# A DLRM tower: feature rows of 28 words, paired evictions, interleaved hi and lo matmuls, and a last tile in thirds

**Profile.** The page is one execution under the profiler, slowest core; times in us unless marked ns, Lnnn a source line. Parts: engine busy times, 40 slices in busy tenths (PEclk is TensorE's granted clock), DMA queues, the critical chain, the costliest instruction groups (busy, mean ns, idle before and its releaser), DMA issues.

```text
span 120.5 us, 3424 instructions
## 1 busy us (share of the span) xinstructions
PE 100.6 (84%) x1484; PEld 82.8 (69%) x1484; DVE 67.6 (56%) x130; ACT 67.7 (56%) x84; POOL 68.5 (57%) x64
## 2 busy tenths in 40 slices
PE   4939999968999499999899596559999889587990
PEld 4827787647868287886687475449887779486970
DVE  5399989696999919898986002500462502051032
ACT  4066669999899995999997330310717062003100
POOL 3778778877778777877879777767700000000000
PEclk9995899999999999999999999999999999999999
DMA  1899999999997764120110121212200000000000
GB/s 56 256 377 392 373 379 311 247 326 404 383 308 260 284 243 151 44 49 22 44 44 22 50 64 49 64 50 60 54 27 5 0 5 0 5 5 0 0 0 1
DMA packets 7148, 16.32 MB, mean 135 GB/s; under 512 B 1662, under 2 KB 2430, under 8 KB 7134
## 3 DMA queue, kind: packets, MB, share of 16 engines
q1 hardware_dynamic: 5342, 12.44, 30.5%
q0 software_dynamic: 1792, 3.67, 10.3%
HBM read 16.11 MB, written 0.00 MB: 134 GB/s over the span
## 4 chain that ended last, share of the span: by engine, by line
PE 50%; POOL 22%; issue 14%; DMA 7%; ACT 3%; DVE 2%; DVEq 0%
POOL rows L218 22%; PE GP L423 10%; PE PM L392 6%; PE PL L451 6%; PE PM L396 5%; DMA rows<-in_tbl,idx 5%; PE PM L464 5%; PE TP L407 4%; PE PL L396 4%; PE TP L451 2%; PE PL L392 2%; PE PL L446 2%; DMA idx<-in_ids 2%; PE TP L464 1%; PE PM L433 1%
## 5 line engine op out<-in xcount | busy, mean ns | idle before, releaser
L218 POOL DMA_INDIRECT rows<-in_tbl,idx x56 | 67.6, 1208 | 18.0 <-issue 16.8
L363 DVE TENSOR_SCALAR hot<-idp,key 128x512 fp32r<-128x512 int32 x89 | 37.4, 484 | 7.9 <-PE PM L396 3.3
L234 ACT ACTIVATE ET<-TP 128x512 f32<-128x512 f32 (+1 forms) x16 | 16.7, 1045 | 8.7 <-PE TP L407 8.7
L326 DVE STREAM_TRANSPOSE G<-GP 128x864 f32<-128x864 f32 x4 | 4.3, 1082 | 27.5 <-PE GP L423 27.5
L423 PE MATMUL GP<-ET 128*27 128x27 f32 x1024 | 12.8, 193 | 6.1 <-issue 5.8
L234 ACT ACTIVATE hi<-raw 128x1024 fp32r<-128x1024 f32 (+1 forms) x12 | 14.1, 1171 | 5.4 <-DMA raw<-in_tbl 5.4
L423 PEld LDWEIGHTS GP<-ET 128*27 128x27 f32 x1024 | 10.8, 104 | 9.0 <-issue 8.3
L351 DVE TENSOR_TENSOR lo<-raw,hi 128x1024 fp32r<-128x1024 f32 (+1 forms) x12 | 15.9, 1327 | 1.2 <-ACT hi L234 1.2
L392 PE MATMUL PL<-hot,hi 128*128 128x512 f32 x52 | 14.1, 413 | 2.4 <-ACT hi L234 2.1
L392 PE MATMUL PM<-hot,hi 128*128 128x512 f32 x54 | 14.1, 403 | 0.1
L396 PE MATMUL PL<-hot,lo 128*128 128x512 f32 x52 | 14.0, 417 | 0.0
(11 more groups left out here) (38 smaller groups left out, 85.3 us busy)
## 6 DMA issues: line engine op xcount, KB each, us to landing
raw<-in_tbl SPq DMA_DIRECT2D x7, 512.0 KB, 8.5
raw<-in_tbl SPq DMA_DIRECT2D x5, 640.0 KB, 4.7
idp<-in_ids_picked SPq DMA_DIRECT2D x12, 256.0 KB, 6.8
rows<-in_tbl,idx POOLq DMA_INDIRECT x56, 4.2
wp<-in_w_pairs SPq DMA_DIRECT2D x1, 702.0 KB
wd<-in_w_dense SPq DMA_DIRECT2D x1, 512.0 KB, 8.1
w2s<-in_W_top SPq DMA_DIRECT2D x1, 512.0 KB, 10.1
xT<-in_x_t SPq DMA_DIRECT2D x1, 256.0 KB, 7.3
```

The source lines that it names most:

```text
L218: pool.indirect_dma_start(out=rows[:, t, k, :], out_offset=None, in_=tables[f], in_offset=bass.IndirectOffsetOnAxis(ap=idx[:, t, f:f + 1], ...
L234: return nc.scalar.activation(dst, src, ACT.Copy)
L363: nc.vector.tensor_scalar(hot[:, q % RING, :], idp[:, j % BUF, :, :].rearrange("k t p -> k (t p)"), key[:, kind(j), c:c + 1], None, ALU.is ...
```

**Starting point.**

| what | value |
|---|---|
| time, median of 3 runs (lowest to highest) | 122.43 us (121.82 to 124.16) |
| profiled execution: time, span | 122.33 us, 120.5 us |
| PE, PEld, DVE, ACT, POOL busy | 100.6, 82.8, 67.6, 67.7, 68.5 us |
| look-up matmuls, `hi` and `lo`: first start, last end | 8.12 us, about 67.5 us |
| products (1024 matmul instructions): first start, last end | 68.7 us, about 106.7 us |
| 16 evictions TP to ET, 12 evictions PL or PM to ET, 1 copy xT to ET | 16.7, 13.7, 1.2 us of ACT |
| one-hot blocks and `lo` on DVE | 37.4 and 15.9 us |
| chain that ended last: PE, POOL, issue, DMA | 50%, 22%, 14%, 7% |

**Reference program.**

```python
# 512 samples, 26 embedding tables (12 of them with 1000 or 1250 rows), rows of 128 floats
e = jnp.stack([tbl_f[ids[:, f]] for f in range(26)], axis=1)          # (512, 26, 128)
sd = jnp.einsum('bfd,bd->bf', e, x)                                  # x: dense features (512, 128)
ss = jnp.einsum('bfd,bgd->bfg', e, e)
z = jnp.concatenate([x, sd, ss[:, iu, ju]], axis=1)                  # iu, ju: pairs above the diagonal
h = jnp.concatenate([z, x], axis=1)                                  # 607 features
h = jnp.maximum(h @ W_top1 + b_top1, 0.0)                            # 512
h = jnp.maximum(h @ W_top2 + b_top2, 0.0)                            # 256
y = h @ W_top3
```

**Patch.**

- `ET` is [P, 512, 28], sample by sample, with the feature innermost. Dense features are no longer copied from `xT`: they are loaded once more as rows (`xr`) and transposed as a 15th slot, so a tile has banks of 4, 4, 4 and 3 slots where it had 4, 4, 4 and 2. An eviction from TP writes 4 (or 3) neighbouring words for each sample, in the order sample, feature.
- Looked-up features are evicted in groups of tables, [0], [1, 2], [3, 4], ... [11]: seven evictions for twelve tables, five of 128x1024 with two neighbouring words. The banks rotate over three places of two banks (both GP tensors and `L`), and the two memsets of GP are gone.
- Within a table each block's `hi` matmul is followed by its `lo` matmul on the same one-hot block. `lo` is made in three pieces, between one-hot blocks of the table before; `hi` and `lo` have three buffers, the one-hot ring 14 (it was 12). Table 0 is loaded on ScalarE's queue and its `hi` made in two halves.
- Row buffers hold two tiles instead of four, with a wait of GpSimd for the tile two before.
- Products of a tile run without transposes or layers in between; layers follow a fixed order, with all of the third tile's first layer ahead of the last products, and its second layer right behind them.
- The last tile's swap, transposes, first-layer matmuls and ReLU go in pieces, and its second bias comes by a matmul.

```diff
-        ET = sb("ET", [P, T, SLOT, P // SLOT, NF])
+        ET = sb("ET", [P, NT, EW])
-            copy(ET[:, t, :, :, fs[0]:fs[-1] + 1].rearrange("d r q f -> d f q r"),
-                 TP[i % 2][:, 0:len(fs), :].rearrange("d f (q r) -> d f q r", r=SLOT)).then_inc(s_et, 1)
+                copy(ET[:, P * t:P * (t + 1), fs[0]:fs[-1] + 1],
+                     TP[k % 2][:, 0:len(fs), :].rearrange("d f p -> d p f")).then_inc(s_et, 1)
...
-            def picked(j):
-                act.wait_ge(s_used, used(j + 1))
-                copy(ET[:, :, :, :, NGA + 1 + j].rearrange("d t r q -> d t q r"),
-                     PB[j % 2][:, :].rearrange("d (t q r) -> d t q r", t=T, r=SLOT)).then_inc(s_pc, 1)
+            def picked(g):
+                js = GROUPS[g]
+                act.wait_ge(s_used, used(js[-1] + 1))
+                first = NGA + 1 + js[0]
+                copy(ET[:, :, first:first + len(js)],
+                     place(g)[:, 0:512 * len(js)].rearrange("d (k n) -> d n k", k=len(js))).then_inc(s_pc, 1)
...
+            load_table(act, 0)
             split_hi(0)
             one_hot(0)
+            split_hi(1)
             for j in range(NP):
+                if j + 2 < NP:
+                    split_hi(j + 2)
                 if j + 1 < NP:
-                    split_hi(j + 1)
                     one_hot(j + 1)
...
             def swap(t):   # vector
+                turned(1, 22)
+                turned(22, NF)
+                circular(0, 1)
+                turned(NF, 31)
+                turned(31, ROWS)
+                circular(1, 3)
+                circular(2, 4)
...
             def one_hot(j):   # vector
                     nc.vector.tensor_scalar(hot[:, q % RING, :], ..., ALU.is_equal).then_inc(s_hot[1], 1)
+                    made += 1
+                    if 1 <= j < NP - 1 and made % 2 == 0 and made // 2 <= LO_PARTS:
+                        split_lo(j + 1, made // 2 - 1)
...
             def look_up(j):   # tensor
+                    pe.wait_ge(s_hi, j + 2)
+                    for k in range(LO_PARTS):
+                        pe.wait_ge(s_lo, LO_PARTS * j + k + 1)
+                        for c in lo_part(j, k):
+                            main(c)
+                            rest(c)
...
+            transposes(8)
+            products(0)
+            transposes(9)
+            products(1)
+            pair_transposes(0)
+            layer1(0)
+            transposes(10)
+            pair_transposes(1)
+            transposes(11)
+            products(2)
+            layer1(1)
+            transposes(12)
+            pair_transposes(2)
+            transposes(13)
+            layer2(0)
+            layer1(2)
+            transposes(14)
+            transposes(15)
+            layer2(1)
+            products(3)
+            layer2(2)
+            last_transposes(0)
+            last_dense(range(3))
+            last_pairs(0, range(3))
+            last_transposes(1)
+            last_dense(range(3, 4))
+            last_pairs(0, range(3, 4))
+            last_transposes(2)
+            last_pairs(1, range(4))
+            last_pairs(2, range(4))
+            layer2(3)
```

More of the change, by code:

```diff
@@ L9 @@
 T = 4
+NT = T * 128
 SH = NF // 2
@@ L14 @@
 ZP = ZF * SH
+EW = 28
 QB = 4
@@ L29, with groups, dlrm_kernel @@
 BUF = 4
[L30 to L38, removed]
-H1, H2 = 512, 256
-def dlrm_kernel(nc, x_t, ids, ids_picked, tables, w_pairs, w_dense, b1, w2, b2, w3, out):
+SPLITS = 3
+RING = 14
+LO_PARTS = 3
+ROW_TILES = 2
+H1, H2 = 512, 256
+XS = NGA
+NB = -(-(NGA + 1) // QB)
+AFTER_TABLE = {1: (0,), 3: (1,), 4: (2,), 5: (3,), 6: (4,), 8: (5,), 9: (6,), 10: (7,)}
+TURNS = [("rows", i) for i in range(10)] + [("pairs", 0), ("rows", 10), ("pairs", 1), ("rows", 11), ("rows", 12),
+         ("pairs", 2), ("rows", 13), ("rows", 14), ("rows", 15), ("pairs", 3)]
+def groups():
+    out = []
+    for j in range(NP):
+        slot = NGA + 1 + j
+        if out and slot % 2 == 1:
+            out[-1].append(j)
+        else:
+            out.append([j])
+    return out
+GROUPS = groups()
+def dlrm_kernel(nc, x, x_t, ids, ids_picked, tables, w_pairs, w_dense, b1, w2, b2, w3, out):
     fp32, fp32r, i32 = mybir.dt.float32, mybir.dt.float32r, mybir.dt.int32
@@ L58, in dlrm_kernel @@
         idx = sb("idx", [P, T, F], i32)
-        rows = sb("rows", [P, T, NGA, P])
+        rows = sb("rows", [P, ROW_TILES, NGA, P])
+        xr = sb("xr", [P, T, P])
         idp = sb("idp", [P, BUF, T, P], i32)
@@ L82, in dlrm_kernel @@
         w3s = sb("w3s", [P, H2])
+        one = sb("one", [1, P])
         zero = sb("zero", [P, P])
@@ L88, in dlrm_kernel @@
         GP = [ps(f"GP{i}", [P, SLOT, SLOT]) for i in range(2)]
[L89 to L93, removed]
+        L = ps("L", [P, 2, 512])
+        s_ids, s_x, s_xr, s_wp, s_wd, s_w2, s_bw = (sem(n) for n in ("s_ids", "s_x", "s_xr", "s_wp", "s_wd", "s_w2", "s_bw"))
+        s_gath = [[sem(f"s_gath{t}_{n}") for n in range(NB)] for t in range(T)]
         s_zero = sem("s_zero")
@@ L120, in dlrm_kernel, with flat, group_of, place @@
         block = ctx.enter_context(nc.Block())
[L122 to L129, removed]
+        def flat(b):
+            return GP[b][:, :, :].rearrange("p r g -> p (r g)")
+        def group_of(j):
+            return [g for g, js in enumerate(GROUPS) if j in js][0]
+        def place(g):
+            return flat(g % 3) if g % 3 < 2 else L[:, :, :].rearrange("p b n -> p (b n)")
+        def bank_of(j):
+            g = group_of(j)
+            k = GROUPS[g].index(j)
+            return place(g)[:, 512 * k:512 * (k + 1)]
+        def last_parts(c):
+            if c == 0:
+                return L[:, 0, 0:P]
+            if c < 3:
+                return flat(T % 2)[:, 512 * (c - 1):512 * (c - 1) + P]
+            return flat((T - 1) % 2)[:, 0:P]
+        def last_turned(i):
+            return TP[(turn("pairs", T - 1) + i) % 2][0:ZP, 0, :]
+        def turn(kind, n):
+            return TURNS.index((kind, n))
         def slots(n):
-            return range(QB * n, min(QB * n + QB, NGA))
+            return range(QB * n, min(QB * n + QB, NGA + 1))
         def used(j):
@@ L148, in kind, with lo_part @@
             return sorted(set(CH)).index(CH[j])
[L150 to L162, removed]
+        def lo_part(j, k):
+            return range(CH[j] * k // LO_PARTS, CH[j] * (k + 1) // LO_PARTS)
         def load_table(queue, j):
@@ L187, in load_picked @@
                     load_ids(sp, j)
-            for j in range(BUF + 1):
+            for j in range(BUF):
                 load_picked(j)
+            sp.dma_start(xr[:, :, :], x.rearrange("(p t) d -> p t d", t=T)).then_inc(s_xr, 16)
+            load_picked(BUF)
             sp.dma_start(xT[:, :, :], x_t).then_inc(s_x, 16)
@@ L217, in _ @@
                 for k, f in enumerate(GATHERED):
+                    if t >= ROW_TILES and k % QB == 0:
+                        pool.wait_ge(s_tp, NB * (t - ROW_TILES) + k // QB + 1)
                     pool.indirect_dma_start(
[L219 removed]
+                        out=rows[:, t % ROW_TILES, k, :], out_offset=None, in_=tables[f],
                         in_offset=bass.IndirectOffsetOnAxis(ap=idx[:, t, f:f + 1], axis=0),
                     ).then_inc(s_gath[t][k // QB], 16)
[L223 to L227, removed]
[L228 to L229 removed]
         @block.scalar
@@ L234, in copy, with features @@
                 return nc.scalar.activation(dst, src, ACT.Copy)
+            def features(i):
+                t, n = i // NB, i % NB
+                k = turn("rows", i)
+                act.wait_ge(s_tp, i + 1)
+                fs = slots(n)
+                copy(ET[:, P * t:P * (t + 1), fs[0]:fs[-1] + 1],
+                     TP[k % 2][:, 0:len(fs), :].rearrange("d f p -> d p f")).then_inc(s_et, 1)
             def pairs(t):
-                act.wait_ge(s_z, t + 1)
+                tp = TP[turn("pairs", t) % 2]
                 if t == 0:
@@ L242, in pairs @@
                     act.wait_ge(s_l1, t - 1)
-                copy(zT[0:ZP, t % 2, :, :], PM[0:ZP, 0:ZT * P].rearrange("k (i p) -> k i p", i=ZT)).then_inc(s_zc, 1)
+                if t < T - 1:
+                    act.wait_ge(s_z, ZT * (t + 1))
+                    copy(zT[0:ZP, t % 2, :, :], tp[0:ZP, 0:ZT, :]).then_inc(s_zc, 1)
+                else:
+                    for i in range(ZT):
+                        act.wait_ge(s_z, ZT * t + i + 1)
+                        copy(zT[0:ZP, t % 2, i, :], last_turned(i)).then_inc(s_zc, 1)
@@ L245, in relu1 @@
             def relu1(t):
-                act.wait_ge(s_l1, t + 1)
                 if t >= 2:
                     act.wait_ge(s_l2, t - 1)
-                nc.scalar.activation(h1T[:, t % 2, :, :].rearrange("k c p -> k (c p)"), first_layer(t),
-                                     ACT.Relu).then_inc(s_h1, 1)
+                if t < T - 1:
+                    act.wait_ge(s_l1, t + 1)
```

(181 more changed lines are left out.)

108 lines of the change are left out of this document (52 added, 56 removed).

**Estimate beforehand.** Three stretches make the time: look-ups, fed too slowly by VectorE and ScalarE, the middle, and the last tile's chain. Terms -3.5 +2 -5.3 gave near 115.5 us; predicted 115, range 110.5 to 119.5.

**Outcome.** Change in run time: +3.0%.

The changed kernel takes 126.01 us (median of 4 runs, 125.22 to 127.34) against 123.19 us for the kernel before (median of 4, 121.82 to 124.16): a ratio of 1.030, with a 95% interval of 1.016 to 1.043. It is slower; faster by 6% had been forecast. Medians are of all runs of a kernel, and ratios compare only those runs that lie within 1.5% of its fastest. Its profiled execution is its longest one (127.34 us, span 125.5 us, mean granted clock 0.918); its other three runs had mean clocks of 0.930, 0.959 and 0.959 and took 126.45, 125.22 and 125.57 us.

The account below looks back on a forecast made before the run.

Parts of the forecast that it names:

- shorter look-ups: Look-up stretch: cheaper ScalarE evictions and an earlier start with table 0 take off 3.5 us, ending near 64.
- a middle 2 us longer: First to last products: 40 us instead of 38, from +1.8 first layer, +0.6 dense features, -0.6 hidden transposes.
- a tail 5.3 us shorter: Last products to last score: about 6.3 us instead of 11.6, by moving, overlapping and dropping steps.
- 6 us of idle issue, which I let stand: TensorE's idle time in the middle, 68.71 to 106.65 us, beyond its work: 6 us, assumed unchanged.
- strongest way to no gain: VectorE holds look-ups until 69 us, unwoven middle waits 3 us more, tail's gain only balances: 122 us.
- 1.74 + 3.55 + 1.74: Tail matmul terms: 1.74 us third tile's second layer, moved under the swap; 3.55 first layer, two thirds run early.
- 700 and 1400: ScalarE's look-up evictions into ET, in ns: near 700 with neighbouring words, near 1400 for each of five double ones.
- The 13 us: ScalarE time in the look-ups that cheaper and double evictions would free: about 13 us.
- the feeder: In the look-ups VectorE, making 36 pieces of lo instead of 12, becomes the engine that feeds TensorE.

Follow-up runs that it names:

- filler: Changed kernel with two extra unread look-up matmuls after each products quarter but the last: tiles 0, 1, 3, 127.61 us; tiles 0, 3 (paired with pauses), 129.11 us.

**Why the prediction was wrong.**

The forecast was 115 us from 122.4, by shorter look-ups (-3.5), a middle 2 us longer, and a tail 5.3 us shorter. The measured time was 126.0 against 123.2. Of the 11 us missed, the middle has 6.0, the tail 4.1 and the look-ups 1.

**Main cause: the new order of the middle.** The change runs each tile's 256 product matmuls nearly unbroken, where the kernel before put transposes, pair transposes and layers between pieces of them. With only the middle woven again, and every other part of the change kept, the kernel took 119.8 us, 6.2 less than as changed and 2% less than before. With only the unweaving put into the kernel before, that kernel got slower by 3.5% (126.5 and 126.7 us in its shortest runs, 129.0 as the median of five, against 122.9).

**The step that failed** was "6 us of idle issue, which I let stand", in the term that put the middle at 40 us; it took 46.0. That idle time is no constant. Products of 27 columns run at 64 in 0.67 us, 10.5 ns each, but their instructions arrive in blocks: where nearly nothing but products runs, TensorE starts afresh exactly 128 matmuls later, 3.57 and 3.73 us later in the changed kernel, while a block of products is worked off in 1.3 us at full clock. Long instructions between short ones hide that; a layer behind the products does not. The gaps of TensorE in the changed kernel:

```profile
PE GP L537 <- issue: 7.4, 5, 2.0
...
PE L L564 <- issue: 1.8, 1, 1.8
```

That is 9.2 us, against 6.6 in the kernel before (7.8 less the 1.2 ahead of its first product) and 3.4 in the woven one. The middle of the three, first to last products, before, changed and woven (length, then busy us of TensorE's matmuls, and so on; the last three are granted clock, DMA share, GB/s):

```profile
68.71:106.65 37.94, 30.76 (x1158) 27.05 (x1158) 8.66 (x15) 10.30 (x13) 14.15 (x15) 1.00 0.12 31
```

```profile
66.23:112.20 45.97, 34.77 (x1172) 31.64 (x1172) 9.00 (x27) 6.87 (x14) 14.16 (x15) 0.85 0.10 26
```

```profile
65.84:106.19 40.35, 35.23 (x1172) 31.77 (x1172) 9.03 (x27) 7.20 (x14) 15.09 (x16) 0.87 0.12 31
```

The changed and the woven kernel keep TensorE busy equally long (34.8 and 35.2 us) at nearly the same clock (0.85 and 0.87). What the weaving won back is idle time alone, 11.2 against 5.1 us, and 5.8 us of that is gaps.

Three things speak for the supply of short instructions as the source of the gaps. With half of the products left out the gaps were 0.8 us and the kernel took 109.3 us, 16.7 less, where the left-out work is worth 5.4. Matmuls worth 2.0 us, put between the last tile's products, lengthened them by 0.1 us (4.54 to 4.65): they ran in what had been a gap of 2 us. And other transfers were not in the way there: over the last tile's products the DMA engines were busy for 1% of the time. What sets the pace of one block per 3.6 us stays open. The Trainium skill (Runtime: NRT & Kernel Launch, Instruction fetch mechanics) says that instructions are refilled in blocks of 256 and that crossing to the next is mostly hidden. The trace agrees on the block, and not on the hiding: where all 256 are short, the crossing costs 0.7 to 2 us.

**The clock was not in the sum at all.** After about 5 us of products with gaps, the granted clock fell from 2.4 to 1.2 GHz, for about 13 us in the profiled execution and again for 3 us after the last products. The first layer that follows tile 1's products took 6.4 us instead of 4.3 (the same stretch at full clock, with half the products left out), and the third tile's second layer 3.4 instead of 1.8. The Trainium skill (TensorE: Matmul & The Clock Gate, Part 1) says that the clock is gated by how busy TensorE has been; the trace agrees, since a pause in place of filler brought half clock to the eight matmuls behind it (3.3 against 1.8 us). But the clock is not what set the changed kernel apart from the woven one. At a mean clock of 0.957 to 0.959 the kernel before took 122.9 us, the changed one 125.2 and 125.6, and the woven one 119.7 and 120.0. The changed kernel's four runs go from a mean clock of 0.918 and 127.3 us to 0.959 and 125.2: by an estimate from these means some 10 us more at half clock, which cost 2 us. The kernel before took 122.9 us both at a mean clock of 0.985 and at 0.957. In the kernel before with only the unweaving, whose middle grew by 4.9 us, the longer busy time, which is mostly the half clock, was half of that.

What the middle's 8.0 us against the kernel before are made of: 4.0 more of idle time, which is 2.6 more of gaps and about 1.5 more of waits for ScalarE's evictions of gathered rows (weaving did not undo these: the woven kernel has 1.7 of them); and 4.0 more of busy time. Of that, 1.8 is the third tile's first layer, now wholly ahead of the last products, which was forecast. About 2 are left, mostly the half clock, an estimate by difference. Clock and gaps overlap, since a slower block of products leaves a shorter gap behind it, so this split is rough; the total and its origin in the order are not. The prediction's strongest way to no gain did name the unwoven middle, with 3 us for waits on swaps and evictions; those waits grew by half of that, and the gaps and the clock it did not name.

**The tail was mis-sized.** Forecast was 6.3 us from last products to last score; measured were 10.4, and 8.9 with the clock up (woven kernel). The forecast let two thirds of the first layer run while VectorE turned the last third, and the third tile's second layer in the same time. VectorE's turning takes 2.4 us (112.24 to 114.67), and the second layer alone fills 1.8 of them (3.4 at half clock). After it TensorE runs in the woven kernel without a pause through 0.3 us of transposes, 3.6 of first layer and 2.6 of bias and second layer. The bias by a matmul, 0.6 of these, had no price in the forecast. So TensorE works for some 8.4 of the 8.9 us. The forecast's own terms already give 7.0 for it (1.74 + 3.55 + 1.74), more than the 6.3 that it allowed. Cutting the chain in thirds lets TensorE start earlier, but it is busy with other work then: the tail is bounded by TensorE's work, not by the chain of waits.

**The look-ups went as forecast.** They ended at 65.0 us against 67.5 before; 64 was forecast. Evictions with four neighbouring words took 590 ns instead of 1165, and the five double ones 1160 to 1200 each, against 1140 for each single one. I had put them at 700 and 1400. The 13 us that this was to free on ScalarE do not come out of those terms, which give 11; 11.1 were measured (67.7 to 56.6). VectorE is now the feeder, as expected: between 10 and 62 us it is busy for 49.7 of 52 us, and TensorE waits 2.6 us for its one-hot blocks.

**What to carry to other kernels.**

When a change reorders an engine's program, look at the mean length of instructions in each stretch, not only at the sum of their work: here a run of matmuls of 10.5 ns with its weight loads was held to 128 per 3.6 us, and the same matmuls cost nothing extra when longer ones stood between them. Weave short instructions with long ones, and treat idle time called "issue" as something that the order makes and that can grow. When a serial chain at the end is cut into pieces, count the work that its engine has to do there anyway; if that already fills the time, the pieces gain little.

**What the runs showed of the hardware.**

- ScalarE's eviction of 512 elements per partition from PSUM takes 590 ns when it writes runs of four neighbouring words, 1140 to 1165 when it writes single words far apart, and 1160 to 1200 for 1024 elements in runs of two.
- Where products run with little between them, they start afresh every 128 matmuls, 3.45 to 3.83 us apart: in the changed kernel, with the middle woven again, with filler, and in the kernel before, as it was and unwoven.
- The granted clock fell to 1.2 GHz in or right behind products with gaps: from 71 to 84 us in the changed kernel, 72 to 82 with the middle woven again, 75 to 89 in the kernel before with its products unbroken, and 92 to 98 behind the one gapped tile when the other three had filler. The kernel before, with 6.6 us of gaps, kept its full clock there in its profiled execution. With half of the products left out the clock fell only in the look-ups (38 to 42 us), behind a wait of 1.6 us of TensorE.
